# The second scaled output row moves from GpSimd to ScalarE in a fused GNN and expert-FFN kernel

**Trace summary.** One profiled execution on the slowest core, in us unless ns is written; L12 is line 12 of the kernel. 1 busy time (PEld: TensorE's weight loads), 2 busy tenths in 40 slices (PEclk: granted clock), 3 DMA queues, 4 the chain that ended last, 5 costly groups with the idle time before them and its releaser, 6 DMA issues.

```text
span 505.1 us, 6062 instructions
## 1 busy us (share of the span) xinstructions
PE 467.1 (92%) x2310; PEld 232.9 (46%) x2310; DVE 136.8 (27%) x362; ACT 60.6 (12%) x113; POOL 33.9 (7%) x52
## 2 busy tenths in 40 slices
PE   7999999999999999999999999997898889789892
PEld 6666665666568344344344353342243224224352
DVE  6674697437117210010010020010010002001165
ACT  1110212002003020020020110110020011002100
POOL 3252240000000000310000000000000000000000
PEclk9999999999999999999999999999999999999996
DMA  8889998876999999999999999999999999999800
GB/s 312 301 309 402 401 400 292 285 269 238 425 427 421 425 424 425 424 425 421 423 428 424 423 425 428 421 423 427 427 421 426 426 424 423 426 428 420 361 1 31
DMA packets 32541, 190.22 MB, mean 377 GB/s; under 512 B 5423, under 2 KB 5631, under 8 KB 18190
## 3 DMA queue, kind: packets, MB, share of 16 engines
q1 hardware_dynamic: 31694, 189.94, 92.3%
q0 software_dynamic: 544, 0.05, 0.1%
q10 hardware_dynamic: 288, 0.03, 0.0%
HBM read 189.62 MB, written 0.39 MB: 376 GB/s over the span
## 4 chain that ended last, share of the span: by engine, by line
PE 61%; SPq 16%; DMA 14%; DVE 5%; issue 2%; ACT 1%; POOL 0%; DVEq 0%
PE ps L1293 17%; PE ps L1266 16%; PE ps L1088 11%; SPq L378 8%; DMA chunk<-in_L_ffn_W 7%; PE ps L1048 6%; DMA lower<-in_L_ffn_W 6%; SPq L314 3%; SPq L373 3%; PE ps L1279 2%; PE ps L1076 2%; PE ps L1103 2%; PE ps L1228 2%; DMA slot<-in_L_gnn_W 1%; SPq L324 1%
## 5 line engine op out<-in xcount | busy, mean ns | idle before, releaser
L1293 PE MATMUL ps<-lower,hidden 128*64 128x384 f32 x600 | 103.2, 491 | 7.2 <-DMA lower<-in_L_ffn_W 7.2
L1266 PE MATMUL ps<-chunk,gathered 128*64 128x512 f32 x408 | 92.8, 597 | 10.0 <-DMA chunk<-in_L_ffn_W 10.0
L1293 PEld LDWEIGHTS ps<-lower,hidden 128*64 128x64 f32 x600 | 41.5, 136 | 59.5 <-issue 44.2
L1048 PE MATMUL ps<-slot,xT 128*128 128x384 f32 x192 | 64.1, 488 | 0.3 <-DMA slot<-in_L_gnn_W 0.3
L1266 PEld LDWEIGHTS ps<-chunk,gathered 128*64 128x64 f32 x408 | 27.4, 136 | 67.2 <-issue 47.0
L1088 PE MATMUL ps<-slot,eluT 128*128 128x384 f32 x168 | 55.3, 486 | 0.0
L873 DVE TENSOR_TENSOR biased<-ps,b_T 128x384 f32<-128x384 f32 x32 | 17.1, 555 | 133.6 <-PE ps L1279 133.6
L1048 PEld LDWEIGHTS ps<-slot,xT 128*128 128x128 f32 x192 | 35.6, 190 | 22.9 <-issue 0.4
L1266 PE MATMUL ps<-extra,gathered 128*64 128x512 f32 x168 | 38.9, 598 | 4.8 <-DMA extra<-in_L_ffn_W 4.6
L1088 PEld LDWEIGHTS ps<-slot,eluT 128*128 128x128 f32 x168 | 31.5, 190 | 20.7
L881 DVE TENSOR_SCALAR place_top<-slot_no,rank,small 128x128 f32<-128x128 f32 x8 | 2.8, 346 | 138.0 <-PE ps L1316 138.0
(11 more groups left out here) (288 smaller groups left out, 282.5 us busy)
## 6 DMA issues: line engine op xcount, KB each, us to landing
lower<-in_L_ffn_W SPq DMA_DIRECT2D x50, 1152.0 KB, 27.5
chunk<-in_L_ffn_W SPq DMA_DIRECT2D x34, 1536.0 KB, 24.1
slot<-in_L_gnn_W SPq DMA_DIRECT2D x31, 1152.0 KB, 12.4
extra<-in_L_ffn_W SPq DMA_DIRECT2D x14, 1536.0 KB, 29.1
lower_on<-in_L_ffn_W SPq DMA_DIRECT2D x14, 1152.0 KB, 32.3
slot<-in_L_gnn_W SPq DMA_DIRECT2D x3, 384.0 KB, 4.8
x_sb<-in_x SPq DMA_DIRECT2D x1, 384.0 KB, 3.3
out<-xc SPq DMA_DIRECT2D x1, 384.0 KB, 2.4
```

The lines of the kernel that those rows point to most:

```text
L1048: last = T.matmul(ps[:, 2 * (h % 2) + b, 0:HB], xT[:, 3 * half + k, :], slots[n % RING][:, k, b * HB:(b + 1) * HB], start=(n % 2 == 0 and ...
L1266: last = T.matmul(ps[b * CAP:(b + 1) * CAP, s, 0:BANK], gathered[:, k, :], upper_homes[k][:, at:at + BANK], start=(k == 0), stop=(k == KT ...
L1293: last = T.matmul(ps[c * CAP:(c + 1) * CAP, 4, 0:HB], hidden[:, q, k, b, :], lower_homes[i][:, k, c * HB:(c + 1) * HB], start=(i == 0 and ...
```

**Starting point.**

- median of 3 executions: 506.97 us (506.94 to 507.37)
- the profiled execution's own time: 506.94 us
- its span in the trace: 505.1 us
- busy: TensorE matmuls: 467.1 us (92%)
- busy: VectorE: 136.8 us (27%)
- busy: ScalarE: 60.6 us (12%)
- busy: GpSimd: 33.9 us (7%)
- read from HBM: 189.62 MB

**Task.**

```python
x = x + gnn(layernorm(x), edge_index, ...)          # 128 x 768, 8 heads, then 1
def ffn(x):                                         # x is layernorm(x) of the line above
    probs = softmax(x @ Wg + bg)                    # 8 experts, the largest taken
    comb = one_hot(argmax(probs), 8) * max(probs)
    h = gelu(einsum('bnd,edh->ebnh', x, W1) + b1)   # W1: 8 x 768 x 3072
    y = einsum('ebnh,ehd->ebnd', h, W2) + b2        # W2: 8 x 3072 x 768
    ffn_out = einsum('ebnd,bne->bnd', y, comb)
    v = clip(ffn_out @ Wv + bv, -3, 3)
    mask = sigmoid(x @ Wm + bm) >= 12th largest
    gr, gi = diagonal of inverse(T(v) - i)          # T tridiagonal, 128 long
    feats = clip(stack([gr, gi]) * mask, -10, 10)   # 128 x 2
    return ffn_out + bk_scale * (feats @ Wo + bo)   # Wo: 2 x 768
x = x + ffn(layernorm(x))
```

**Change tried.** The multiply of the second row by `minus_bk` is taken out of GpSimd's program, with the two waits ahead of it. ScalarE's program gets it, as an activation with a scale, right behind the multiply of the first row, and a wait for `minus_ready` ahead of both. Only the second of the two now signals, and VectorE waits for one signal in place of two.

```diff
--- before.py
+++ after.py
@@ -459,10 +459,6 @@
             G.partition_broadcast(wo_rows[:, :, :].rearrange("p a c -> p (a c)"),
                                   wo_rows[0:1, :, :].rearrange("p a c -> p (a c)")).then_inc(end_spread, 1)
             G.partition_broadcast(wv_row[:, :], wv_row[0:1, :]).then_inc(end_spread, 1)
-            pool.wait_ge(end_spread, 1)
-            pool.wait_ge(minus_ready, 1)
-            G.tensor_tensor(wo_rows[:, 1, :], wo_rows[:, 1, :], minus_bk[:, :].to_broadcast([P, D]),
-                            ALU.mult).then_inc(rows_scaled, 1)
 
 
         @block.scalar
@@ -558,7 +554,9 @@
                 round_(r)
 
             act.wait_ge(end_spread, 1)
-            S.activation(wo_rows[:, 0, :], wo_rows[:, 0, :], ACT.Identity, scale=bk_c[:, :]).then_inc(rows_scaled, 1)
+            act.wait_ge(minus_ready, 1)
+            S.activation(wo_rows[:, 0, :], wo_rows[:, 0, :], ACT.Identity, scale=bk_c[:, :])
+            S.activation(wo_rows[:, 1, :], wo_rows[:, 1, :], ACT.Identity, scale=minus_bk[:, :]).then_inc(rows_scaled, 1)
             act.wait_ge(last_dot, 1)
             take_y(rounds)
 
@@ -993,7 +991,7 @@
                                  own_step[:, :].unsqueeze(2).to_broadcast([P, CL, 2]), ALU.mult))
             step(V.reduce_sum(feats[:, :], cf_f[:, :, :].rearrange("p j c -> p c j"), AX))
             step(V.tensor_scalar(feats[:, :], feats[:, :], FCLAMP, -FCLAMP, ALU.min, ALU.max))
-            dve.wait_ge(rows_scaled, 2)
+            dve.wait_ge(rows_scaled, 1)
             dve.wait_ge(scattered, rounds)
             dve.wait_ge(bias_added, 1)
             step(V.scalar_tensor_tensor(out=blocks(xc[:, :]), in0=blocks(wo_rows[:, 0, :]), scalar=feats[:, 0:1],
```

**Outcome.** New time over old: 1.0164, so slower.

The changed kernel took 515.64 us (median of 4 runs, 513.85 to 516.12), against 506.96 us for the kernel before beside it. The ratio is 1.0164, 95% interval 1.0138 to 1.0190. The kernel became 8.7 us slower. The profiled execution took 514.13 us with a span of 512.3 us, 7.2 us more than before.

What follows compares the result with a forecast made beforehand. The prediction took the stream of expert weights to bound the kernel from about 160 us, ending in a serial tail of VectorE and TensorE. With 0 us removed and 0 us added on the path, it forecast 507.0 us, range 506.5 to 507.6 us.

Steps and rivals of the forecast that it cites:

- What is removed lies off the path and gives nothing: GpSimd's multiply at 225.1 us, 1.46 us long, over 275 us before its result is read: removing it gains nothing.
- the sum of 0 us: On the path, 0 us removed and 0 us added, leaving the time at 507.0 us.
- The ScalarE part: Behind ScalarE's multiply at 472.82 us: the added one takes 0.92 us, idle time shrinks to about 8.1 us, copy unmoved.
- The way to the slower side: Last weight load lands 1.2 us late, giving 508.2 us; chance of slower by over 0.2%: 0.07.
- one wait of 30.49 us: In the chain that ended last: a 30.49 us wait for a load of the second weights, up to 479.86 us.

**Why the prediction was wrong.**

**The main cause.** GpSimd sits idle for 5.80 to 11.10 us when it goes from iota and tensor operations (called ordinary here) to partition broadcasts or back, as if it had to load other code (a swap), and at the start of an execution it is in the state in which the kernel's own end leaves it. The removed multiply was GpSimd's last instruction and its only ordinary one behind two broadcasts; it was what brought the ordinary state back, in 9.63 us of idle time near 220 us that nobody waited for. Without it the kernel ends in the broadcast's state, and the swap moves to the first iota of the next execution, which TensorE, VectorE and so the whole graph stage wait for: it began at 9.50 us in place of 1.09 us. Both kernels change kind four times in an execution, so the change adds no swap; it moves one from where nobody waits to the start. With the change kept and one multiply of 128x1 put behind the broadcasts, the kernel took 506.83 us, as before. With the kernel before left whole and one small broadcast put last, it took 515.41 us. That a start finds the state of the kernel's own end, and not always the same one, is shown by a broadcast put ahead of the first iota: it ran at 0.96 us without a swap in the kernel that ends with a broadcast, and at 9.08 us, behind 8.25 us of idle time, in the one that ends with a multiply. What keeps the state between two executions, and what a kernel finds behind another kernel, was not tested.

The Trainium skill (GPSIMD Engine Reference, section 2.1, Instruction dispatch) says that code for GpSimd can be loaded at run time, and that the first call after such a load pays about 6 us, with no instruction visible for it. The traces fit the kind: an instruction MODIFY_POOL_CONFIG, which the source does not have, is shown with 0.001 to 0.127 us, and the wait behind it as "issue", for which the profile shows no cause. That code is loaded in these waits is not seen in them. On the size the measurement decides: these waits were 5.80 to 11.10 us here, and most were longer than the 6 us.

**"What is removed lies off the path and gives nothing" was the step that failed.** The prediction counted the multiply by its own 1.46 us and by who reads its result. Both were right, and the sum of 0 us was still wrong, because the instruction had a side effect that no reader of its result shows: the swap back, a term that the prediction did not have, cost 8.41 us at the first iota and 7.19 us at the end. The view of the tile wo_rows in the trace of before held the sign of it: 17.9 us of idle time, in two pieces, that ended with "issue", 8.27 us ahead of the first broadcast and 9.63 us ahead of the multiply. A 1.46 us operation behind 9.63 us of unexplained idle time should have been asked what that time was.

**The ScalarE part was right.** The added multiply was forecast at 0.92 us with the idle time behind it shrinking to about 8.1 us; it took 0.92 us and 8.14 us were left. The rows were ready at 481.78 us (480.86 + 0.92), 25.7 us before their use at 507.47 us. This part costs nothing: with it in place and one small multiply put last on GpSimd, the ratio to before was 0.9995, interval 0.9985 to 1.0005.

**The way to the slower side was sought in the wrong place.** It was put into the last weight load, at 1.2 us, a few per cent of "one wait of 30.49 us". Those 30.49 us are the load's stretch of the chain; TensorE itself sat idle for 0.51 us until that load came, and for 0.50 us after the change. The end of the kernel did not stretch: from the last dot product to the first use of the rows it took 18.22 us before (500.28 - 482.06) and 18.23 us after (507.47 - 489.24). The loss was 8.41 us at the first iota and 7.19 us at the end, so 1.2 us were won back. ScalarE's evacuation (its copy out of the matmul's result) of the first head came 8.05 us late (15.88 and 23.93 us), that of the last of the eight 7.08 us late (82.53 and 89.61 us). The traces show three pieces of it. The small matmuls ahead of the first one on graph weights took 4.84 us before and 4.47 us after. The matmuls on the graph weights waited 0.3 us for loads before, and 0.0 after, as these had more time to arrive. And 0.67 us were won between the seventh and the eighth head: there a VectorE operation of 128x384 took 1.15 us before and 0.48 us after, and in both traces it ended 0.2 us behind a GpSimd broadcast that ran beside it; that it waited for the broadcast was not tested. From then on the weight stream ran at full rate in both (1.01 DMA share from 200 to 450 us), and the delay stayed: 7.08 us where GpSimd loads the rows of `Wo` (202.14 and 209.22 us), 7.18 us at the last dot product.

**The size.** The profiled executions differ by 7.2 us, the medians by 8.7 us. The swap varies: the iota began at 9.50 us in the profiled execution of the changed kernel, which took 514.13 us, at 9.90 us in one of 515.46 us (the kernel before with one small broadcast put last) and at 10.07 us in one of 515.69 us (the changed kernel with a memset put last). The longer swap goes with the longer time, but the times grow faster than the iota's start. Most of the rest stands right behind it, in ten small matmuls on the identity. First the changed kernel, then the kernel before with a broadcast put last:

```profile
14.62 1.28 PE L1016 MATMUL ps<-ident 128*128 128x128 f32 x10
15.82 8.01 PE L1046 MATMUL ps<-slot,xT 128*128 128x384 f32 x24
```

```profile
15.32 2.15 PE L1019 MATMUL ps<-ident 128*128 128x128 f32 x10
17.30 7.91 PE L1049 MATMUL ps<-slot,xT 128*128 128x384 f32 x24
```

The ten took 1.28 us in the changed kernel, 1.43 us before and 2.15 and 2.31 us in the other two. The granted clock of TensorE was 1.00 of full speed in this stretch of all four traces, so that row does not explain the difference, and what does stays open. The profiled execution of the changed kernel had both the shortest swap at its start and the shortest matmuls of these three; its other executions, of which 515.64 us is the median, have only their times and spans on record.

**What to carry to other kernels.**

An instruction on GpSimd can be worth more than its result: it also decides what GpSimd is ready for, for the next instruction and for the next execution. When a change takes the last ordinary operation behind broadcasts away, or puts a broadcast last, look at GpSimd's first instruction and at every idle time of about 6 us or more that ends with "issue", and count the changes of kind on the path. If the kernel starts with ordinary operations and ends with a broadcast, one tiny ordinary operation behind it (0.18 us here) moves the swap to where nobody waits.

**What the hardware showed that was not expected.**

- A change at the end of GpSimd's program moved its start: in the kernel before, one more broadcast of 0.28 us that ended near 242 us cost 8.2 us (515.41 against 507.25 us) at the other end of the kernel.
- A swap between broadcasts and ordinary operations, in either direction, showed as 5.80 to 11.10 us of idle time, and the same place varied from kernel to kernel. Ahead of the broadcast of the output rows it was 8.27 us before, 8.03 us after the change, 7.87 us with a small multiply put last, 7.06 us with a broadcast put last and 6.95 us with a memset put last. Ahead of the graph stage's first broadcasts it was 9.30 us before and 6.86 us after; the 5.80 us stood there too, with a broadcast put first in the changed kernel.
- A memset needs no swap: put last in the changed kernel, it ran at 222.78 us straight behind the broadcast, and in the same trace the constants' memsets ran at 0.25 us while the iota behind them waited until 10.07 us.
